# One fused block (gated scan attention, then a mixture of experts): loads, filler matmuls and the first steps in a new order on every engine, W1's first split in other waits

### Which function is being tuned?

```python
x = L0_attn_x                                  # 4 x 1024 x 256, f32
mod = silu(c) @ wmod                           # six rows of 256 for each batch: sa, ca, ga, sb, cb, gb
ga, gb = sign(g) * max(|g|, 0.25)              # each of the two gates
h = layernorm(x) * (1 + ca) + sa
q, v = h @ Wq.T, h @ Wv.T
state_t = sigmoid(beta) * state_(t-1) + v_t    # along each sequence
y = layernorm(q * state) * ln_gamma + ln_beta
x = x + ga * ((y * silu(h @ Wg.T)) @ Wo.T)
h = layernorm(x) * (1 + cb) + sb
probs = softmax(h @ Wr + br)                   # 8 experts, the best 2 of each token, capacity 1229
ye = gelu(buf @ W1[e] + b1[e]) @ W2[e] + b2[e] # 256 -> 1024 -> 256, on the tokens gathered for expert e
x = x + gb * (gated sum of a token's two rows)
```

### What does the change do?

Sync and ScalarE issue the first loads in another order: wmod's fourth to sixth parts go out after the first normalised rows, the later groups of x after more weights, and the second gate's broadcast (GB) is cut off the other two and put behind x. W1 and W2 of expert 1 wait for two more chunks of gathered rows. TensorE multiplies zeros in its first waits, turns x ahead of the mod columns, and has its fillers in the routing placed anew; the positions of first choices count into both choices' columns, in place of a sum made by VectorE. VectorE puts the statistics of groups 1 and 2 and the third weight's low part later. Expert 0's W1 is split after the last attention step and behind the loads' count, not in steps 7 to 11.

```diff
@@ sync engine: loads
             load_x(0, 0)
             load_attn_w(1)
+            load_attn_w(0)
+            sp.wait_ge(s_attnw[1], 16)
             load_x(1, 1)
-            load_attn_w(0)
-            load_x(2, 0)
             load_attn_w(2)
...
-            load_attn_w(3)
-            for g in range(3, XFIRST):
+            for g in range(2, XFIRST):
                 load_x(g, g % 2)
+                if g == 2:
+                    load_attn_w(3)
...
-            sp.wait_ge(s_modrow, 2)
             sp.wait_ge(s_modr2, 2)
-            sp.dma_start(mod_rows[:, 1:4, :], modr[:, 1:4, :]).then_inc(s_modout, 16)
+            sp.dma_start(mod_rows[:, 1:3, :], modr[:, 1:3, :]).then_inc(s_modout, 16)
             sp.wait_ge(s_modout, 32)
             sp.dma_start(MB[:, :, 1:3, :], mod_rows[:, 1:3, :].partition_broadcast(P)).then_inc(s_mb, 16)
-            sp.dma_start(GB[:], mod_rows[:, 3, :].partition_broadcast(P)).then_inc(s_mb, 16)
...
             for g in range(XFIRST + 2, GROUPS):
                 load_x(g, g % 2)
+            sp.wait_ge(s_modrow, 2)
+            sp.dma_start(mod_rows[:, 3, :], modr[:, 3, :]).then_inc(s_modout, 16)
+            sp.wait_ge(s_modout, 48)
+            sp.dma_start(GB[:], mod_rows[:, 3, :].partition_broadcast(P)).then_inc(s_gb, 16)
             store_x1(1)
-            sp.wait_ge(s_mb, 32)
+            sp.wait_ge(s_gb, 16)
...
             sp.wait_ge(s_first, 16 * FIRST)
+            for c in range(2):
+                sp.wait_ge(s_gat[0][c], gathered(0, 0, c))
             load_w1(1)
             load_w2(1)
@@ ScalarE
-            act.dma_start(wm[:, :, 2 * D:4 * D], wmod_k[:, :, 2 * D:4 * D]).then_inc(s_modga_in, 16)
-            act.dma_start(wm[:, :, 4 * D:], wmod_k[:, :, 4 * D:]).then_inc(s_modrest_in, 16)
+            act.dma_start(wm[:, :, 2 * D:3 * D], wmod_k[:, :, 2 * D:3 * D]).then_inc(s_modga_in, 16)
...
             attn_w_hi(1)
             x_normed(0)
+            act.dma_start(wm[:, :, 3 * D:], wmod_k[:, :, 3 * D:]).then_inc(s_modrest_in, 16)
             attn_w_hi(0)
-            attn_w_hi(2)
             h_rows(0)
             h_hi(0)
+            attn_w_hi(2)
             for s in range(GROUPS):
...
-                if 7 <= s < 9:
-                    first_w1_hi(s - 7)
...
             last_z_hi()
+            for i in range(KD):
+                first_w1_hi(i)
             h2_turned(GROUPS - 3)
@@ TensorE
-            mod_columns()
+            def spin_zeros(n):
+
+                for _ in range(n):
+                    pe.matmul(psum[:, BN, 0:P], zeros[:, 0:P], zeros[:, 0:P], start=True, stop=True)
+
+            pe.wait_ge(s_zeros, 1)
+            spin_zeros(13)
+            pe.wait_ge(s_sct, 1)
+            spin_zeros(8)
             pe.wait_ge(s_pc, 4)
             turn_xn(0)
+            mod_columns()
             pe.wait_ge(s_modga_in, 16)
-            mod_rows(BO, 2, 2).then_inc(s_modps, 1)
+            mod_rows(BO, 2, 1).then_inc(s_modps, 1)
+            spin_zeros(3)
+            pe.wait_ge(s_h32, KD)
+            spin_zeros(5)
             for s in range(GROUPS):
...
                 if s == 0:
                     pe.wait_ge(s_modrest_in, 16)
+                    pe.wait_ge(s_modrow, 1)
+                    mod_rows(BO, 3, 1, D).then_inc(s_modps, 1)
                     mod_rows(BH, 4, 1)
...
-            def tile_ahead_of(k, t):
-
-                n = TILES - 1 - t
-                return pe.matmul(tiles_of(k, t + 1, TILES), onesb[:],
-                                 OH[:, k * TILES + t, :].unsqueeze(1).broadcast_to([P, n, E]), start=False,
-                                 stop=(k == 1 and n == 1))
-
             def positions(k, ts):
 
                 for t in ts:
-                    mm = tile_ahead_of(k, t)
+                    j = k * TILES + t
+                    n = J - 1 - j
+                    mm = pe.matmul(psum[:, BY, (j + 1) * E:].rearrange("p (j e) -> p j e", e=E), onesb[:],
+                                   OH[:, j, :].unsqueeze(1).broadcast_to([P, n, E]), start=False, stop=(n == 1))
                 return mm
...
             ahead_in_tile(0, 0)
-            positions(0, range(0, 2))
-            spin_attention(2, BO)
+            positions(0, range(0, 3))
             logits(GROUPS - 3)
-            positions(0, range(2, 7))
-            spin_attention(2, BO)
+            positions(0, range(3, 10))
             turn_h2(GROUPS - 2)
-            positions(0, range(7, 11))
-            spin_attention(1, BO)
+            positions(0, range(10, 13))
             logits(GROUPS - 2)
             turn_h2(GROUPS - 1)
-            positions(0, range(11, TA))
+            positions(0, range(13, 16))
             logits(GROUPS - 1)
+            positions(0, range(16, TA))
...
-            positions(0, range(TA, TILES - 1))
-            pe.wait_ge(s_tot0, 1)
-            pe.matmul(tiles_of(1, 0, TILES), onesb[:], tot0[:].unsqueeze(1).broadcast_to([P, TILES, E]), start=False,
-                      stop=False)
+            positions(0, range(TA, TILES))
...
-            spin(16)
+            spin(10)
...
                     mm = pe.matmul(first_slots, ohlo[:, j // PAIR, :, j % PAIR], ohv0[:, j // PAIR, :, j % PAIR],
                                    start=(j == 0), stop=(j == J - 1))
+                if n < 3:
+                    spin(1)
...
-            for n in range(3):
-                other_slots(n)
+            spin(8)
+            other_slots(0)
+            spin(2)
+            other_slots(1)
+            spin(2)
+            other_slots(2)
+            spin(4)
             first_rows()
             other_slots(3)
+            spin(3)
             pe.wait_ge(s_load, 1)
@@ VectorE
-                    v.scalar_tensor_tensor(out=lg, in0=OH[:, ts, :], scalar=NEG, in1=LG[:, ts, :], op0=ALU.mult,
-                                           op1=ALU.add).then_inc(s_rv, 1)
-                    chain[0] += 1
-                    if ts.stop == TILES:
-                        with nc.allow_low_precision("counts of at most 32"):
-                            v.tensor_reduce(tot0[:], OH[:, 0:TILES, :].rearrange("p t e -> p e t"), AX_X, ALU.add)\
-                                .then_inc(s_tot0, 1)
-                    v.wait_ge(s_rv, chain[0])
+                    link(v.scalar_tensor_tensor(out=lg, in0=OH[:, ts, :], scalar=NEG, in1=LG[:, ts, :], op0=ALU.mult,
+                                                op1=ALU.add))
...
-            for g in range(2):
-                x_stats(g)
-                means("x", g)
+            x_stats(0)
+            means("x", 0)
             attn_w_lo(0, 1)
             attn_w_lo(1, 0)
             mod_columns()
-            attn_w_lo(2, 2)
-            x_stats(2)
-            means("x", 2)
+            attention_gate_row()
             h_lo(0)
-            attention_gate_row()
+            x_stats(1)
+            means("x", 1)
             for s in range(GROUPS - 1):
                 states(s)
                 y_product(s)
+                if s == 0:
+                    attn_w_lo(2, 2)
+                    x_stats(2)
+                    means("x", 2)
...
-                if s == 1:
-                    second_gate_row()
-                if 8 <= s < 12:
-                    first_w1_lo((s - 8) // 2, s % 2)
+                if 1 <= s < 3:
+                    second_gate_row(s - 1)
...
             logits_in(GROUPS - 2)
+            first_w1_lo(0)
             logits_in(GROUPS - 1)
...
             v.tensor_tensor(load[:], taken[:, 0, :], taken[:, 1, :], ALU.add).then_inc(s_load, 1)
+            first_w1_lo(1)
```

### What did one profiled run look like?

The page is one execution under the profiler, slowest core; times in us unless marked ns, Lnnn a source line. Parts: engine busy times, 40 slices in busy tenths (PEclk is TensorE's granted clock), DMA queues, the critical chain, the costliest instruction groups (busy, mean ns, idle before and its releaser), DMA issues.

```text
span 609.1 us, 11920 instructions
## 1 busy us (share of the span) xinstructions
PE 571.9 (94%) x4232; PEld 542.2 (89%) x4232; DVE 450.3 (74%) x1056; ACT 263.8 (43%) x478; POOL 338.6 (56%) x357
## 2 busy tenths in 40 slices
PE   4988989999886999999999999999999999999993
PEld 2778989999776899899999989989989989998993
DVE  3798859999788687786777687877669765686643
ACT  4666757667340454352343261444244433244200
POOL 6258866777755715545535757455666553442333
PEclk9999979999988899999999999999999999999997
DMA  7357642342234907634734755754574662332223
GB/s 262 87 159 216 215 156 88 105 150 95 87 106 99 307 30 155 151 61 86 193 81 80 211 109 97 184 121 79 109 215 79 157 144 43 74 72 26 27 29 36
DMA packets 55026, 72.77 MB, mean 119 GB/s; under 512 B 9128, under 2 KB 45868, under 8 KB 54832
## 3 DMA queue, kind: packets, MB, share of 16 engines
q0 software_dynamic: 17488, 31.16, 27.1%
q1 hardware_dynamic: 36368, 39.16, 20.4%
q10 hardware_dynamic: 1104, 1.58, 0.7%
HBM read 47.84 MB, written 24.04 MB: 118 GB/s over the span
## 4 chain that ended last, share of the span: by engine, by line
PE 65%; DVE 8%; issue 3%; POOL 2%; ACT 1%; DMA 1%; DVEq 0%; POOLq 0%; ACTq 0%
PE psum L338 20%; PE psum L340 20%; PE psum L339 20%; PE psum L1172 3%; DVE glo L1773 2%; PE psum L936 1%; DVE W1lo L1756 1%; DVE ghi L1771 1%; DMA xg<-token_rows,gidx 1%; PE psum L995 1%; DVE ohlo L1647 1%; POOL rs L547 1%; DVE yu L1741 1%; ACT hThi L859 0%; POOL xn L576 0%
## 5 line engine op out<-in xcount | busy, mean ns | idle before, releaser
L659 POOL DMA_INDIRECT out<-yb,sidx x77 | 122.1, 1586 | 175.8 <-DVE yb L1745 143.0
L868 ACT ACTIVATE g<-psum,b1c 128x512 f32<-128x512 f32 (+2 forms) x168 | 102.1, 613 | 128.4 <-PE psum L340 124.9
L338 PE MATMUL psum<-W2hi,ghi 128*128 128x256 f32 (+1 forms) x536 | 151.9, 283 | 0.7 <-DVE yu L1741 0.7
L340 PE MATMUL psum<-W2hi,glo 128*128 128x256 f32 (+1 forms) x536 | 151.5, 283 | 0.0
L339 PE MATMUL psum<-W2lo,ghi 128*128 128x256 f32 (+1 forms) x536 | 151.1, 282 | 0.0
L338 PE MATMUL psum<-hThi,W1hi 128*128 128x384 f32 (+3 forms) x344 | 121.2, 352 | 1.0 <-DVE hTlo L1710 0.8
L340 PE MATMUL psum<-hThi,W1lo 128*128 128x384 f32 (+3 forms) x344 | 118.8, 345 | 0.0
L339 PE MATMUL psum<-hTlo,W1hi 128*128 128x384 f32 (+3 forms) x344 | 118.6, 345 | 0.0
L644 POOL DMA_INDIRECT xg<-token_rows,gidx x80 | 91.8, 1147 | 29.8 <-issue 29.2
L1773 DVE TENSOR_TENSOR glo<-g,ghi 128x512 fp32r<-128x512 f32 (+2 forms) x168 | 100.9, 600 | 5.8
L338 PEld LDWEIGHTS psum<-W2hi,ghi 128*128 128x128 f32 (+1 forms) x536 | 101.0, 189 | 1.5 <-DVE yu L1741 1.3
(11 more groups left out here) (192 smaller groups left out, 963.2 us busy)
## 6 DMA issues: line engine op xcount, KB each, us to landing
W1raw<-w SPq DMA_DIRECT2D x8, 1024.0 KB, 6.1
W2raw<-w SPq DMA_DIRECT2D x8, 1024.0 KB, 5.8
X<-x SPq DMA_DIRECT2D x16, 256.0 KB, 3.4
out<-x SPq DMA_DIRECT2D x16, 256.0 KB, 2.3
token_rows<-GB SPq DMA_DIRECT2D x16, 256.0 KB, 3.2
token_rows<-h SPq DMA_DIRECT2D x16, 256.0 KB, 2.6
wm<-wmod ACTq DMA_DIRECT2D x3, 512.0 KB, 8.0
out<-zeros SPq DMA_DIRECT2D x1, 1280.0 KB, 5.6
```

The lines of the kernel that those rows point to most:

```text
L338: eng.matmul(dst, lh, rh, start=(i == 0), stop=False)
L340: mm = eng.matmul(dst, ll, rh, start=False, stop=(i == n - 1))
L659: pool.indirect_dma_start(out=out, out_offset=bass.IndirectOffsetOnAxis(ap=sidx[:, e, t:t + 1].bitcast(U32), axis=0), in_=yb[:, t, :], in_ ...
L868: act.activation(g32[m % NG][:, 0:n], psum[:, m % 4, 0:n], ACT.Gelu_apprx_tanh, bias=b1c[:, e, m:m + 1]).then_inc(s_gelu, 1)
```

### How long did it take before?

| what | value |
|---|---|
| median of 3 runs | 608.01 us (607.8 to 610.07) |
| the profiled execution | 611.31 us, its span 609.1 us |
| TensorE matmul busy (PE) | 571.9 us, 94% |
| TensorE weight load busy (PEld) | 542.2 us, 89% |
| VectorE (DVE), GpSimd (POOL), ScalarE (ACT) busy | 450.3, 338.6, 263.8 us |
| chain that ended last | PE 65%, DVE 8%, issue 3%, POOL 2% |

### What did the forecast say?

TensorE was taken to set the pace nearly everywhere the change acts. Gains of 2 + 0.5 + 2 + 1.5 + 0.3 made 6.3 us, taken as 5.5 for the unsure clock: 602.5 us, range 598.5 to 606.5.

### Did it help?

The kernel now needs 1.0% less time.

The kernel after takes 602.35 us (median of 4 runs, 602.2 to 603.19), the kernel before 607.9 us in its 4 runs (606.37 to 610.07). The ratio is 0.9897, with a 95% interval of 0.9856 to 0.9938. The profiled execution after took 602.34 us, with a span of 600.6 us. The profiled execution before, at 611.31 us, lies 3.4 us above the median of its kernel, so the spans of the two traces are 8.5 us apart where the medians are 5.6 us apart.

The account below looks back on a forecast made before the run.

Parts of the forecast that it names:

- W1's split fits waits of over 1 us and costs nothing: Splitting expert 0's W1 in its new place, behind the last attention step, was to fit existing waits and cost nothing.
- work moved off the other engines wins little: From 60 to 100 us TensorE is busy for 37.28 of 40 us, so relieving other engines there was to win little.
- the mean clock of 0.91: Slower case: extra matmuls bring another half-clock stretch like that from 60 to 100 us, costing 3.6 us; slower had chance 0.05.
- The start, 2 us: Ahead of step 0, taking mod columns and the third weight's load out of the first product's way was to win 2 us.
- The 0.5 us in steps 0 to 2: In steps 0 to 2, the smaller broadcast was to give back more than postponed statistics cost: 0.5 us won.
- The held loads, 2 us: In the routing, holding back expert 1's weights was to land the last gather, then 6.33 us, about 2 us earlier.
- The fillers at full clock, 1.5 us: From 200 to 204 us, fillers in the waits were to give the first expert's products full clock, saving about 1.5 us.
- VectorE's sum taken out, 0.3 us: In the routing, dropping VectorE's sum of 0.52 us for wider position matmuls was to win 0.3 us.

### Why the time was forecast well and its main cause was not

**The main cause: where W1's split stood.** Before, ScalarE copied the high part of expert 0's W1 in steps 7 and 8 of attention ahead of y's normalised rows, and the first copy had to wait for GpSimd's last low part of the scaled output weight (`wolo`). ScalarE stood for 3.43 us, y's rows came about 2 us late, TensorE was busy for only 2.01 us of the 4 from 80 us, and from 84 to 92 us its clock was 0.51 and then 0.64 as the mean of 4 us each. From VectorE's product q * state of step 7 to that of step 15 it took 73.39 us, and 68.05 us after the change. Moving this split alone made the kernel 0.8% faster (ratio 0.992, 0.9891 to 0.9949), of 1.03% for the whole change. With everything changed but this split, it was 0.24% faster (0.9976, 0.9957 to 0.9995). With the split in the same steps but behind ScalarE's other work, it took 603.28 us, ratio 0.9904, and step 7 to step 15 took 68.77 us. So the place ahead of y's rows cost 4.6 of the 5.3 us, and the work 0.7 us. How much of the 4.6 us is the wait and how much the copy itself is open.

**"W1's split fits waits of over 1 us and costs nothing", and work moved off the other engines wins little: wrong.** This is the step that failed. It argued from a mean over 40 us, 37.28 us busy on TensorE. That mean hid both a gap of 2 us and 7 us at about half clock, in which the engine counts as busy; put back alone, the split cost 0.79% of the kernel before, or 4.8 us. The prediction named the mean clock of 0.91 there and the 3.6 us that it costs, but took it as something that might come a second time, and did not ask what the engine had waited for just ahead of it. The trace of before had the answer in one row, a wait of 3.43 us of ScalarE for `wolo`.

**The start, 2 us: the mechanism right, the size open.** The first step's product q * state does come 1.73 us earlier (17.59 against 19.32 us). In step 1 only 0.32 us of it was left: the turn of group 1 waited 1.03 us for rows whose statistics had been put later, and one more part of the mod rows stood in step 0, 1.89 us against 1.03 us. In step 7 it was 0.81 us between the two traces, and 0.7 us on average over three traces with the old start and five with the new. But with the start alone put back, the kernel took 604.62 us, ratio 0.9928 (0.9903 to 0.9953) against 0.9897 (0.9856 to 0.9938), and its trace was 2.12 us later in step 7 than that of the change. So the start is worth something between 0.7 and 2 us.

**The 0.5 us in steps 0 to 2: not found.** TensorE's busy time from 35 to 40 us went from 3.47 to 3.67 us, and the lead over the kernel before fell in those steps, from 1.73 to 0.96 us.

**The held loads, 2 us: the delay shown, its place another, its price open.** The last gather of the first chunk took 6.3 us in the trace that the prediction read, but 3.9 and 3.7 us in two other kernels with the same early loads. It was the second chunk's last gather that came late each time: 8.8, 6.6 and 8.5 us to land with expert 1's weights loaded at once, 3.7 to 4.2 us in four kernels with the loads held. With the hold alone taken out TensorE waited 3.12 us for it in the longest of four executions, and the kernel took 605.08 us, ratio 0.9923 (0.9896 to 0.995) against 0.9897 (0.9856 to 0.9938). In the trace of the kernel with W1 moved alone, where the loads were not held either, TensorE did not wait for the second chunk. The Trainium skill, in "DMA: Bandwidth & Descriptors", section "Issuing engines are not separate DMA queues", says that transfers issued by different engines end up on the same 16 DMA engines and interleave. The trace agrees: the loads were issued by the sync engine, and GpSimd's gather was what came late.

**The fillers at full clock, 1.5 us: the half clock shown, the size open.** With the old fillers the first products ran at a mean clock of 0.70 from 192 to 196 us in place of 1.00, and the kernel took 605.25 us, ratio 0.9937 (0.9916 to 0.9959) against 0.9897 (0.9856 to 0.9938). These intervals overlap too.

**VectorE's sum taken out, 0.3 us: nothing.** From VectorE's product of step 15 to its position product in the routing it took 24.29 us with the sum and 24.30 us without, with W1's split in the steps. With the split behind the steps it took 24.57 and 24.52 us. So no gain shows, and W1's split costs 0.2 to 0.3 us in its new place.

**Why the total still came out at 602.5 against 602.35 us: by luck.** Two errors of the same size cancelled. W1's split was counted with nothing and gave 0.8%, or 4.8 us. All the other terms were counted with 6.3 us, cut to 5.5 by hand for the clock, and gave about 1.5 us together: with W1's split alone put back the kernel was 0.24% faster than before, and with W1 moved alone it was 0.23% slower than with the whole change. Much of the difference comes from reading the routing in one execution that lies 3.4 us above the median of its kernel: from the position product to expert 0's first matmul of 512 columns it took 27.46 us there, and 25.17 us with the same routing in the kernel with W1 moved alone, against 24.88 us after the change. Putting back start, loads or fillers one at a time costs 0.31%, 0.26% and 0.40%, more in sum than the 0.24% they win together. The intervals are 0.2% to 0.4% wide on each side, so how that 1.5 us splits among the three stays open, and so does whether they add up at all.

### What carries over to other kernels?

When a stretch shows a low granted clock, look at the few microseconds ahead of it for what TensorE waited for. The low clock is then the second half of that wait's price: here about 2 us of idle time were followed by 7 us at about half clock. A copy that nobody needs for 100 us still belongs behind the work that a busier engine needs now, above all if it waits for a third engine. And ask of such a wait whether it is needed: here ScalarE waited until 80.29 us for `wolo`, though the memory that the copy writes had been read for the last time by 71.17 us. Whether a shorter wait alone would have won as much was not measured. A mean over a long stretch in which TensorE counts as busy is no proof that nothing can be won there.

### What did the runs show of the hardware?

The low clock around step 8 followed a gap. It read 0.51 and 0.50 from 84 to 88 us in the two kernels where TensorE had been busy for 2.01 and 1.88 us of the 4 us ahead, its longest single wait there 1.67 and 1.80 us. It read 1.00 in the six kernels without that gap, as where the same 4 us had 3.90 us busy. The Trainium skill, in "TensorE: Matmul & The Clock Gate", section "Part 1: The HAM clock gate", says that the array's clock is 1.2 or 2.4 GHz depending on how busy the engine has been of late. The trace agrees: the two levels stand in the rows as 0.50 and 1.00, and a value such as 0.74 is read as a stretch with both in it.

The same small matmuls for the mod columns (16 records) took 3.54 us as the engine's first work, and 1.85 us behind 42 records of matmuls of zeros, though the granted clock of the first 20 us reads 1.00 in both traces. The column did not show this difference; the duration of a known group did.

With expert 1's weights loaded at once the time also spread more. The kernel before ranged over 5.4 us in 13 executions on one chip (606.9 to 612.3 us) and 4.3 us in 10 on another, and the kernel after with only the hold taken out over 3.5 us in 4 (603.6 to 607.1 us). With the loads held, the kernel after ranged over 1 us in 4 (602.2 to 603.2 us), and over 1.7 us in 10 with W1's split put back (607.2 to 608.9 us). Four executions are few.
